# One tile's tail of a selective scan: who writes dt, when u is made, one form per state bound, three reorderings, and the input projection a chunk forward

## The chip, the core and the metric

One core of a Trainium2 chip runs the whole program in one launch. The metric is the device time of that launch in microseconds. The engines are TensorE (PE, matmuls; PEld is its weight load), VectorE (DVE), ScalarE (ACT), GpSimd (POOL) and SyncE (SP, which here only issues DMAs). All data are fp32.

## What is computed

Eight sequences of 1024 tokens with 256 features go through four blocks with residuals: a selective scan (Mamba) block, a mixture of 16 experts, a linear attention block and the mixture again. The change is in the first block and in the part of the second that is woven into it. Cut to what matters:

```
def selective_scan(x_conv, delta, A, Bm, Cm, D_param):
    def step(h, inp):
        xt, dt, bt, ct, t = inp
        dA = jnp.exp(jnp.clip(dt[..., None] * A, -10.0, 0.0))
        h = dA * h + dt[..., None] * bt[:, None, :] * xt[..., None]
        hn = jnp.clip(jnp.linalg.norm(h, axis=-1, keepdims=True), 1e-06, None)
        scale = jnp.where(hn > 10.0, 10.0 / hn, jnp.ones_like(hn))
        h = jnp.where(t % 16 == 15, h * scale, h)
        y = jnp.einsum('bn,ben->be', ct, h) + D_param * xt
        return (h, y)
...
xn = layernorm(x, in_norm_alpha, in_norm_bias)
x_in, z = jnp.split(xn @ in_proj_w.T + in_proj_b, 2, axis=-1)
x_conv = silu(causal_conv4(x_in))
Bm, Cm = jnp.split(x_conv @ x_proj_w.T + x_proj_b, 2, axis=-1)
delta = jnp.clip(softplus(x_conv @ dt_proj_w.T + dt_proj_b), 0.0001, 10.0)
y = selective_scan(x_conv, delta, -exp(A_log), Bm, Cm, D_param) * silu(z)
out = layernorm(residual + y @ out_proj_w.T + out_proj_b, norm_alpha, norm_bias)
```

There are 512 inner channels (four blocks of 128 partitions, EB = 4) with 16 states each (N = 16), so 64 state rows in a partition (ST = 64).

## The kernel before

The tokens are cut into 64 tiles of 128 (NTILES), and each tile into eight chunks of 16 tokens (NC, CH), because the states are bounded behind every sixteenth token. Each engine has its own program, written out by hand, with semaphores between them: `pipeline` calls `step(i, k, stages)` for every tile, and inside a step a loop runs over the chunks c = 0 to 7. One step works at several tiles at once: it normalises tile i+4, projects and convolves tile i+3, prepares tile i+1 for the scan, scans tile i, finishes tile i-1, routes tile i-2 and runs the experts of tile i-3. Each engine executes its own queue in order; what an instruction waits for holds up all that is behind it on its engine.

In chunk c of tile i:

- GpSimd writes the inputs of the scan of the next chunk, u times B, into the states buffer `hb` (`inputs`, L339), and the product of the chunk before with C (`product`, L331) into `prod`. Between them it does, in `extra`, u = dt times xcv in chunk 1 (L348), and larger products in chunks 4, 5 and 7.
- ScalarE squares the last states of the chunk (`squares`), writes the decays of the next chunk into PSUM (`exponentials`), takes the logarithm and the exponential of the norms (`norms`, the factor `nf`), and spreads over the chunks 64 activations on dt (`decays`, L394) for the next tile. In chunk 0 it makes the scale of the router's norm (`route_norm`), in chunk 1 its normed rows (`route_norm2`), and in chunk 7 the softplus of the next dt (L548, L550) and the normed rows xn.
- VectorE runs one scan over 64 rows of 17 columns (L915: the first column of a row is the state carried in), two expert sums (L1004), the sum of squares (`reduce`, L923), and in `bound` two forms (L932, L934): one writes the bounded last state into the first column of the other buffer, the other bounds it in place. The scan of the next chunk waits for the first form (`st0`), GpSimd's product for the second (`hs`). Between `reduce` and `bound` stands other work that differs by chunk; in chunk 0 that is the router's row statistics (L937, L940, L943), the clip of dt (L1078), and o1 (L1082, the scaled residual).
- TensorE multiplies by the experts in every chunk (L684), sums the products of two chunks over the states (L658), and has the projections: in chunk 1 the transposes of xn (L721), in chunk 2 the output projection (L730) and the first half of the input projection (L736), in chunk 4 the convolution (L750), in chunk 6 B, C and dt.
- SyncE issues the loads of x and of the broadcast B and C, each behind a wait in one queue.

After the 64 tiles, attention and the second mixture follow on the other engines; GpSimd is idle there.

The lines of the old `dt` on VectorE, which take the softplus from ScalarE and hand it to GpSimd and back to ScalarE:

```
TS(dtt[:, e, :], F0[:, e * P:(e + 1) * P], b_dt[:, e:e + 1], 40.0, ALU.add, ALU.min)   # chunk 7, VectorE, four times
act(dtt[:], dtt[:], ACT.Exp); act(dtt[:], dtt[:], ACT.Ln, bias=1.0)                    # chunk 7, ScalarE
TS(dt[:], dtt[:], 1e-4, 10.0, ALU.max, ALU.min)                                        # next chunk 0, VectorE
TT(u[1 - k][:], dt[:], xcv[1 - k][:], ALU.mult)                                        # chunk 1, GpSimd
```

## Time and profile before

| | |
|---|---|
| median of 3 runs | 4514.08 us (4511.81 to 4515.91) |
| profiled execution | 4514.84 us, span 4512.8 us |
| mean granted TensorE clock | 0.987 of full |
| busy, share of the span | PE 94%, PEld 66%, DVE 80%, ACT 68%, POOL 57% |
| scans | 512 (64 tiles of 8), 2.423 us each |

The span runs from the first to the last instruction of the profiled execution; its own time has some 2 us more around it. Busy shares are means over stages with different limits: GpSimd has work only in the first two thirds of the span. In the rows below a time is counted from the start of the span, and an entry in square brackets is the time for which the engine stood idle before the instruction, with what ended it.

### The profile page before, as it was taken

The numbers are of one execution on the slowest core, as the hardware profiler recorded it, in microseconds if no ns is written. First come the engines' busy times: TensorE is split into PE (matmuls) and PEld (weight loads), VectorE is DVE, ScalarE is ACT, GpSimd is POOL, SyncE is SP. The second block draws the span as 40 slices with busy tenths as digits, with TensorE's granted clock in tenths as the row PEclk, the third lists the DMA queues.
The fourth block names the chain that finished last, engine by engine and source line by source line (L and its number), as shares of the span: only waits on it lengthen the run. The fifth ranks groups of instructions, "written<-read, shape, count | busy, mean of one in ns | idle before, by whom it ended". The sixth has DMA issues, their size and how long they took to land.

```text
span 4512.8 us, 79944 instructions
## 1 busy us (share of the span) xinstructions
PE 4253.3 (94%) x22592; PEld 2960.7 (66%) x22592; DVE 3632.4 (80%) x9610; ACT 3057.9 (68%) x8912; POOL 2588.5 (57%) x1284
## 2 busy tenths in 40 slices
PE   5899999999999999999999999988999999999999
PEld 4777777777777777777777777644444444444444
DVE  3899999999999999999999999855656657566666
ACT  5898888888888888888888888834333332333321
POOL 3988888888888888888888888930000000000000
PEclk8999999999999999999999999999999999999999
DMA  2111111111111111111111111100000000000000
GB/s 101 58 51 62 49 58 53 57 54 57 54 57 54 57 54 57 54 57 54 56 53 54 54 56 55 55 30 22 6 16 16 6 16 6 16 16 7 6 7 10
DMA packets 91560, 187.49 MB, mean 42 GB/s; under 512 B 16160, under 2 KB 58016, under 8 KB 90912
## 3 DMA queue, kind: packets, MB, share of 16 engines
q1 hardware_dynamic: 90272, 180.78, 12.2%
q10 hardware_dynamic: 1152, 5.14, 0.3%
q8 instruction: 56, 0.92, 0.1%
q14 instruction: 80, 0.66, 0.0%
HBM read 168.05 MB, written 17.83 MB: 41 GB/s over the span
## 4 chain that ended last, share of the span: by engine, by line
PE 49%; issue 19%; DVE 18%; POOL 11%; ACT 2%; DVEq 1%; POOLq 0%; DMA 0%; SPq 0%; ACTq 0%
PE ps L684 24%; POOL prod L331 6%; DVE macc L1004 6%; PE ps L658 4%; PE ps L808 3%; POOL hb L339 3%; PE ps L736 2%; PE ps L730 2%; PE ps L750 2%; PE ps L773 2%; PE ps L790 2%; POOL xcv L355 1%; DVE dtt L1189 1%; PE ps_dA L808 1%; PE ps L758 1%
## 5 line engine op out<-in xcount | busy, mean ns | idle before, releaser
L684 PE MATMUL ps<-w_x,mxT 128*128 128x512 f32 x4096 | 1933.7, 601 | 69.6 <-DVE macc L1004 69.6
L1004 DVE SCALAR_TENSOR_TENSOR macc<-ps,gate,macc 128x256 f32<-128x256 f32 x2048 | 977.6, 477 | 498.0 <-PE ps L684 410.0
L915 DVE TENSOR_TENSOR_SCAN hb<-ps_dA,hb 128x1088 f32<-128x1088 f32 x512 | 1240.7, 2423 | 107.4 <-POOL hb L339 99.1
L331 POOL TENSOR_TENSOR prod<-hb,cbc 128x1024 f32<-128x1024 f32 x512 | 1123.1, 2194 | 248.9 <-DVE hb L934 243.5
L339 POOL TENSOR_TENSOR hb<-u,bbc 128x1024 f32<-128x1024 f32 x512 | 1202.0, 2348 | 75.1 <-POOL prod L331 70.9
L394 ACT ACTIVATE zr<-dt,aneg 128x128 f32<-128x128 f32 x4096 | 1240.8, 388 | 1.3 <-DVE dt L1078 1.0
L684 PEld LDWEIGHTS ps<-w_x,mxT 128*128 128x128 f32 x4096 | 727.5, 191 | 739.3 <-issue 604.0
L658 PEld LDWEIGHTS ps<-prod,ident 128*128 128x128 f32 x8192 | 947.5, 192 | 151.9 <-POOL prod L331 91.4
L658 PE MATMUL ps<-prod,ident 128*128 128x128 f32 x8192 | 965.4, 276 | 41.0 <-POOL prod L331 41.0
L403 ACT ACTIVATE ps_dA<-zr 128x1024 f32<-128x1024 f32 x512 | 518.3, 1012 | 0.0
L410 ACT ACTIVATE sq<-hb 128x64 f32<-128x64 f32 x512 | 157.9, 308 | 219.9 <-DVE hb L915 217.4
L450 ACT ACTIVATE ex<-lgt,ms 128x16 f32<-128x16 f32 x128 | 38.4, 300 | 355.1 <-DVE ms L952 355.1
L750 PEld LDWEIGHTS ps<-xin,dcw 128*128 128x128 f32 x2048 | 240.7, 193 | 35.0 <-issue 28.2
L773 PE MATMUL ps<-xcv,w_dt 128*128 128x128 f32 x2048 | 252.3, 283 | 0.0
L773 PEld LDWEIGHTS ps<-xcv,w_dt 128*128 128x128 f32 x2048 | 240.1, 196 | 13.2 <-issue 13.2
L750 PE MATMUL ps<-xin,dcw 128*128 128x128 f32 x2048 | 241.9, 277 | 5.7 <-DVE xin L1120 5.7
L932 DVE SCALAR_TENSOR_TENSOR hb<-ps_dA,hb 128x64 f32<-128x64 f32 x480 | 126.1, 263 | 41.7 <-ACT ps_dA L420 38.6
L416 ACT ACTIVATE nrl<-nrs 128x4 f32<-128x4 f32 x512 | 101.8, 199 | 67.8 <-DVE nrs L923 66.2
L424 ACT ACTIVATE ms<-mmv 128x1 f32<-128x1 f32 x128 | 25.9, 203 | 178.2 <-DVE mmv L940 178.2
L736 PE MATMUL ps<-xnT,w_in 128*128 128x128 f32 x1024 | 131.3, 284 | 10.4 <-ACT xnT L522 10.4
L736 PEld LDWEIGHTS ps<-xnT,w_in 128*128 128x128 f32 x1024 | 130.1, 200 | 14.9 <-ACT xnT L522 11.6
L808 PE MATMUL ps<-zr,prod 128*128 128x512 f32 x288 | 135.3, 596 | 0.0
(193 smaller groups left out, 4848.3 us busy)
## 6 DMA issues: line engine op xcount, KB each, us to landing
bbc<-bcd SPq DMA_DIRECT2D x128, 512.0 KB, 3.8
cbc<-bcd SPq DMA_DIRECT2D x128, 512.0 KB, 3.7
xt<-in_x SPq DMA_DIRECT2D x128, 128.0 KB, 3.6
x2d<-macc SPq DMA_DIRECT2D x64, 128.0 KB, 1.7
out_dram<-macc SPq DMA_DIRECT2D x64, 128.0 KB, 1.7
w_x<-in_w_x ACTq DMA_DIRECT2D x1, 4096.0 KB, 12.6
hb<-x2d SPq DMA_DIRECT2D x32, 128.0 KB, 2.4
sz<-x2d SPq DMA_DIRECT2D x16, 128.0 KB, 2.2
```

Of the source, the lines that this page charges most:

```text
L331: TT(dst, states, cc, ALU.mult).then_inc(M["prodp"], 1)
L339: TT(hb[c % 2][:].rearrange("p (e n) s -> p e n s", e=EB)[:, :, :, 1:SL], u[k][:, :, t0:t0 + CH].rearrange("p e (n s) -> p e n s", n=1).br ...
L394: last = act(zr[k][:, s, :], dt[:, s // N, :], ACT.Relu, bias=10.0, scale=aneg[:, s:s + 1])
L403: act(dA3[:, :, 1:SL], zr[k][:, :, c * CH:(c + 1) * CH], ACT.Exp, bias=-10.0).then_inc(M["dA"], 1)
L658: last = mm(YP[:, h * P:(h + 1) * P], ident[:], prod[h % 2][:, n, :, :].rearrange("p e t -> p (e t)"), start=False, stop=(h == 3 and n == ...
L684: last = mm(banks[p % len(banks)][:], mxT[k][:, j, :], w_x[:, j, p * 512:(p + 1) * 512], start=(j == 0), stop=(j == KD - 1))
L736: last = mm(F0[:, m * P:(m + 1) * P], w_in[:, j, m * P:(m + 1) * P], xnT[:, j, :], start=(j == 0), stop=(j == KD - 1))
L750: last = mm(F0[:, e * P:(e + 1) * P], dcw[:, e * TAPS + t, :], xin[:, e, t:t + P], start=(t == 0), stop=(t == TAPS - 1))
L773: last = mm(F0[:, m * P:(m + 1) * P], w_dt[:, e, m * P:(m + 1) * P], xcv[k][:, e, :], start=(e == 0), stop=(e == EB - 1))
L808: last = mm(QUAD[s % 4][:], w_a[:, w, kk, j * P:(j + 1) * P], xTa[:, kk, g * TG:(g + 1) * TG], start=(kk == 0), stop=(kk == KD - 1))
L915: V.tensor_tensor_scan(states, dA, states, 0.0, ALU.mult, ALU.add).then_inc(M["scan"], 1)
L1004: STT(macc[k][:], banks[(e // 2) % len(banks)][:, (e % 2) * D:(e % 2 + 1) * D], gate[k][:, e:e + 1], macc[k][:], ALU.mult, ALU.add).then_i ...
```

## The change

Six edits in one diff. The bias of dt is no longer added on VectorE but by ScalarE, which takes four exponentials of 128 columns with a bias pointer in place of one of 512 and writes the logarithm to dt itself; the clip to 1e-4 and 10 becomes a clip of the projection before the softplus, between two columns computed once. GpSimd makes u in chunk 0. `bound` writes both places of the last state in one form of 128 columns (the two states buffers are parts of one tile now, so that one access pattern reaches both); where the carried state is also multiplied by a flag (chunk 7 of every second tile) the two forms stay. ScalarE writes the factor for each of the 64 rows. In VectorE's chunks 0, 1 and 3 the order is changed: o1 ahead of the aggregate of the row statistics, the sum of squares ahead of the gate product (L1090), the sum of squares ahead of the router's maximum. The transposes of xn, ScalarE's copies of them and the first half of the input projection each come a chunk earlier.

```
-        hb = [sb(f"hb{k}", [P, ST, SL]) for k in range(2)]
+        HS = ST * SL
+        hbt = sb("hbt", [P, 2 * HS + 2 * CH])
+        hb = [hbt[:, k * HS:(k + 1) * HS].rearrange("p (a s) -> p a s", s=SL) for k in range(2)]
+        ends = (hbt[:, CH:CH + 2 * (HS - CH)].rearrange("p (k r) -> p k r", k=2)[:, ::-1, 0:(ST - 1) * SL + 1:SL],
+                hbt[:].rearrange("p (k r) -> p k r", k=2)[:, :, 0:(ST - 1) * SL + 1:SL])
...
+        dt_hi, dt_lo = (sb(n, [P, EB]) for n in ("dt_hi", "dt_lo"))
...
-        nf = trio[:, ST * SL + 16:ST * SL + 16 + EB]
+        nf = trio[:, ST * SL + 16:ST * SL + 16 + ST]
...
@@ GpSimd, extra @@
-                if c == 1 and "G" in stages:
-                    g.wait_ge(M["dt"], AHEAD + i + 2)
+                if c == 0 and "G" in stages:
+                    g.wait_ge(M["ldt"], AHEAD + i + 2)
                     g.wait_ge(M["xcv"], AHEAD + i + 2)
                     TT(u[1 - k][:], dt[:], xcv[1 - k][:], ALU.mult).then_inc(M["u"], 1)
...
@@ ScalarE, norms @@
-                act(nf, nrl[:], ACT.Exp, scale=-0.5, bias=math.log(10.0)).then_inc(M["ne"], 1)
+                act(nf.rearrange("p (e n) -> p e n", e=EB), nrl[:].rearrange("p (e n) -> p e n", n=1)
+                    .broadcast_to([P, EB, N]), ACT.Exp, scale=-0.5, bias=math.log(10.0)).then_inc(M["ne"], 1)
...
@@ ScalarE, step: from chunk 1 to chunk 0, behind route_norm @@
+                    if c == 0 and F:
+                        a.wait_ge(M["xnT"], AHEAD + i + 3)
+                        a.wait_ge(M["z"], AHEAD + i + 2)
+                        for j in range(KD):
+                            act(xnT[:, j, :], F0[:, j * P:(j + 1) * P], ACT.Identity, bias=be_in[:, j:j + 1],
+                                scale=ga_in[:, j:j + 1]).then_inc(M["xnTs"], 1)
...
@@ ScalarE, step, chunk 7 @@
-                            act(dtt[:], dtt[:], ACT.Exp).then_inc(M["edt"], 1)
+                            for e in range(EB):
+                                last = act(dtt[:, e, :], dtt[:, e, :], ACT.Exp, bias=b_dt[:, e:e + 1])
+                            last.then_inc(M["edt"], 1)
                             a.wait_ge(M["edt"], AHEAD + i + 3)
-                            act(dtt[:], dtt[:], ACT.Ln, bias=1.0).then_inc(M["ldt"], 1)
+                            a.wait_ge(M["u"], AHEAD + (i + 2 if G_ else 0))
+                            act(dt[:], dtt[:], ACT.Ln, bias=1.0).then_inc(M["ldt"], 1)
...
@@ TensorE, step: from chunk 1 to chunk 0, ahead of the sum of quarter 3 @@
+                    if c == 0 and F:
+                        pe.wait_ge(M["xn"], AHEAD + i + 3)
+                        pe.wait_ge(M["dtb"], AHEAD + (i + 2) * EB)
+                        for j in range(KD):
+                            last = nc.tensor.transpose(F0[:, j * P:(j + 1) * P], xn[:, j * P:(j + 1) * P], ident[:])
+                        last.then_inc(M["xnT"], 1)
                     if c == 0 and B:
                         sum_states(i - 1, 3)
...
@@ TensorE, step: from chunk 2 to chunk 1, ahead of route() @@
+                            pe.wait_ge(M["xnTs"], AHEAD + (i + 3) * KD)
+                            for m in range(EB):
+                                for j in range(KD):
+                                    last = mm(F0[:, m * P:(m + 1) * P], w_in[:, j, m * P:(m + 1) * P],
+                                              xnT[:, j, :], start=(j == 0), stop=(j == KD - 1))
+                            last.then_inc(M["xi"], 1)
...
@@ VectorE, scan @@
-                v.wait_ge(M["st0"], AHEAD + q)
+                v.wait_ge(M["hs"], AHEAD + q)
...
@@ VectorE, bound @@
+                if isinstance(top, float):
+                    STT(ends[c % 2], nf.rearrange("p (k m) -> p k m", k=1).broadcast_to([P, 2, ST]), top,
+                        cur[:, :, CH:SL].rearrange("p m k -> p k m").broadcast_to([P, 2, ST]), ALU.min, ALU.mult).then_inc(M["hs"], 1)
+                    return
...
@@ VectorE, chunk 0 @@
-                    route_norm1(i - 2, x1b[k][:])
-                if G_:
-                    v.wait_ge(M["ldt"], AHEAD + i + 2)
-                    v.wait_ge(M["zr"], AHEAD + i + 1)
-                    v.wait_ge(M["u"], AHEAD + i + 1)
-                    TS(dt[:], dtt[:], 1e-4, 10.0, ALU.max, ALU.min).then_inc(M["dt"], 1)
+                    route_norm0(i - 2, x1b[k][:])
                 if B:
                     v.wait_ge(M["xr"], AHEAD + i * 16)
                     v.wait_ge(M["x1"], AHEAD + i - 1)
                     STT(oo[:], xt[1][:], r1b[1 - k][:], ob_row[:], ALU.mult, ALU.add).then_inc(M["o1"], 1)
+                if X_:
+                    route_norm1(i - 2)
                 end(0)
...
@@ VectorE, chunk 1, ahead of the gate product, and chunk 3, behind the sum lgt @@
+                halfway(1)
...
+                    route_logits(i - 2, F1)
                 halfway(3)
+                if X_:
+                    route_scores(i - 2)
...
@@ VectorE, chunk 7 @@
-                        TS(dtt[:, e, :], F0[:, e * P:(e + 1) * P], b_dt[:, e:e + 1], 40.0, ALU.add, ALU.min)\
+                        TS(dtt[:, e, :], F0[:, e * P:(e + 1) * P], dt_hi[:, e:e + 1], dt_lo[:, e:e + 1], ALU.min, ALU.max)\
                             .then_inc(M["dtb"], 1)
...
@@ VectorE, once @@
+            for bound_of, x in ((dt_hi, 10.0), (dt_lo, 1e-4)):
+                TS(bound_of[:], b_dt[:], -1.0, math.log(math.expm1(x)), ALU.mult, ALU.add)
```

`route_norm0` is the first instruction of the old `route_norm1` (the row statistics, L937) and `route_norm1` the rest of it.

## Rows read from the trace of the kernel before

**Rows 1.** Busy time by stretch: us of PE, PEld, DVE, ACT, POOL (instructions), clock, DMA.

```profile
1000.00:2000.00 1000.00, 966.96 (x6336) 769.82 (x6335) 924.65 (x2244) 886.13 (x2662) 889.75 (x440) 1.00 0.17 55
```

**Rows 2.** The chain that ended last, whole span, by engine.

```profile
PE 49%; issue 19%; DVE 18%; POOL 11%; ACT 2%; DVEq 1%; POOLq 0%; DMA 0%; SPq 0%; ACTq 0%
```

**Rows 3.** Waits from 1000 to 2000 us: us in total, times, longest.

```profile
DVE hb L915 <- POOL hb L339: 32.6, 66, 0.8
...
PE ps L684 <- DVE macc L1004: 19.0, 22, 0.9
```

**Rows 4.** VectorE in order of time, chunks 7 to 3: start, us, instruction.

```profile
1021.95 0.45 DVE L994 TENSOR_TENSOR selp<-ex,rest 128x16 f32<-128x16 f32 x1
...
1022.75 0.26 DVE L934 SCALAR_TENSOR_TENSOR hb<-ps_dA,hb 128x64 f32<-128x64 f32 x1
...
1026.54 0.40 DVE L937 BATCH_NORM_STATS2 mst<-x1b 128x6 f32<-128x256 f32 x1
...
1027.42 0.65 DVE L1078 TENSOR_SCALAR dt<-dtt 128x512 f32<-128x512 f32 x1
1027.99 0.47 DVE L1082 SCALAR_TENSOR_TENSOR oo<-xt,r1b,ob_row 128x256 f32<-128x256 f32 x1
1028.38 0.26 DVE L932 SCALAR_TENSOR_TENSOR hb<-ps_dA,hb 128x64 f32<-128x64 f32 x1
1028.56 0.26 DVE L934 SCALAR_TENSOR_TENSOR hb<-ps_dA,hb 128x64 f32<-128x64 f32 x1
...
1033.78 2.42 DVE L915 TENSOR_TENSOR_SCAN hb<-ps_dA,hb 128x1088 f32<-128x1088 f32 x1
...
1039.68 2.42 DVE L915 TENSOR_TENSOR_SCAN hb<-ps_dA,hb 128x1088 f32<-128x1088 f32 x1 [0.80 <-POOL hb L339]
...
1043.24 0.18 DVE L950 MAX8 mx<-lgt 128x8 f32<-128x16 f32 x1 [0.16 <-DVE lgt L947]
...
1045.61 0.26 DVE L934 SCALAR_TENSOR_TENSOR hb<-ps_dA,hb 128x64 f32<-128x64 f32 x1
```

**Rows 5.** GpSimd in order of time, chunks 0 and 1.

```profile
1025.45 2.33 POOL L339 TENSOR_TENSOR hb<-u,bbc 128x1024 f32<-128x1024 f32 x1 [0.17 <-POOL prod L331]
1028.98 2.20 POOL L331 TENSOR_TENSOR prod<-hb,cbc 128x1024 f32<-128x1024 f32 x1 [1.20 <-DVE hb L934]
1031.36 2.34 POOL L339 TENSOR_TENSOR hb<-u,bbc 128x1024 f32<-128x1024 f32 x1 [0.17 <-POOL prod L331]
1033.65 1.27 POOL L348 TENSOR_TENSOR u<-dt,xcv 128x512 f32<-128x512 f32 x1
```

**Rows 6.** All engines in order of time, an early tile's chunk 0.

```profile
118.45 2.34 POOL L339 TENSOR_TENSOR hb<-u,bbc 128x1024 f32<-128x1024 f32 x1 [0.17 <-POOL prod L331]
...
119.02 2.06 DVE L1078 TENSOR_SCALAR dt<-dtt 128x512 f32<-128x512 f32 x1
```

**Rows 7.** ScalarE in order of time, chunks 0 and 1.

```profile
1025.38 0.32 ACT L410 ACTIVATE sq<-hb 128x64 f32<-128x64 f32 x1 [1.30 <-DVE hb L915]
...
1028.10 1.86 ACT L394 ACTIVATE zr<-dt,aneg 128x128 f32<-128x128 f32 x6
...
1031.23 0.31 ACT L410 ACTIVATE sq<-hb 128x64 f32<-128x64 f32 x1 [0.77 <-DVE hb L915]
...
1032.85 0.21 ACT L416 ACTIVATE nrl<-nrs 128x4 f32<-128x4 f32 x1 [0.39 <-DVE nrs L923]
...
1033.30 0.79 ACT L522 ACTIVATE xnT<-ps,be_in,ga_in 128x128 f32<-128x128 f32 x2
```

**Rows 8.** TensorE in order of time, chunk 2.

```profile
1035.69 1.95 PE L736 MATMUL ps<-xnT,w_in 128*128 128x128 f32 x16
```

**Rows 9.** VectorE's groups by form, whole span: busy us, mean ns.

```profile
L1004 DVE SCALAR_TENSOR_TENSOR macc<-ps,gate,macc 128x256 f32<-128x256 f32 x2048 | 977.6, 477 | 498.0 <-PE ps L684 410.0 <-issue 6.5 <-DVE macc L1004 1.8
L934 DVE SCALAR_TENSOR_TENSOR hb<-ps_dA,hb 128x64 f32<-128x64 f32 x512 | 135.2, 264 | 0.0
...
L989 DVE TENSOR_SCALAR ms<-ms 128x1 f32<-128x1 f32 x128 | 34.4, 269 | 2.4
```

More of the change, by code:

```diff
@@ L134, in rows_of @@
             per = bufs[0].shape[1] * bufs[0].shape[2] // D
-            return bufs[t // per][:].rearrange("p a b -> p (a b)")[:, (t % per) * D:(t % per + 1) * D]
+            return bufs[t // per][:, :, :].rearrange("p a b -> p (a b)")[:, (t % per) * D:(t % per + 1) * D]
         def x_rows(n):
@@ L156, in build @@
         s_settle, s_passed = sig("s_settle"), sig("s_passed")
-        dve_m = ("st1", "mv1", "vp", "den", "sx1", "nx", "keep", "xib", "zb", "xcc", "bcv", "dtb", "dt", "scan", "nr",
-                 "st0", "hs", "yg", "o1", "o2", "st3", "mv3", "vc3", "se3", "r3", "o3", "o4")
+        dve_m = ("st1", "mv1", "vp", "den", "sx1", "nx", "keep", "xib", "zb", "xcc", "bcv", "dtb", "scan", "nr",
+                 "hs", "yg", "o1", "o2", "st3", "mv3", "vc3", "se3", "r3", "o3", "o4")
         act_m = ("xn", "carry", "lnp", "r1", "qs", "xnTs", "ez", "lz", "ss", "ex", "lx", "sx", "edt", "ldt", "zr", "dA", "sq", "nl",
@@ L390, in decays @@
                 if lo == 0:
-                    a.wait_ge(M["dt"], AHEAD + i + 1)
+                    a.wait_ge(M["ldt"], AHEAD + i + 1)
                     a.wait_ge(M["dA"], AHEAD + (i - 1) * NC)
@@ L518, in step @@
                                 act(history, ends, ACT.Identity, scale=carry[:, bass.ds(kept, 1)]).then_inc(M["carry"], 1)
-                            a.wait_ge(M["xnT"], AHEAD + i + 3)
-                            a.wait_ge(M["z"], AHEAD + i + 2)
-                            for j in range(KD):
-                                act(xnT[:, j, :], F0[:, j * P:(j + 1) * P], ACT.Identity, bias=be_in[:, j:j + 1],
-                                    scale=ga_in[:, j:j + 1]).then_inc(M["xnTs"], 1)
                         if X_:
@@ L716, in step @@
                     if c == 1:
-                        if F:
-                            pe.wait_ge(M["xn"], AHEAD + i + 3)
-                            pe.wait_ge(M["dtb"], AHEAD + (i + 2) * EB)
-                            for j in range(KD):
-                                last = nc.tensor.transpose(F0[:, j * P:(j + 1) * P], xn[:, j * P:(j + 1) * P], ident[:])
-                            last.then_inc(M["xnT"], 1)
                         if X_:
@@ L725, in step @@
                             route(i - 2, k, F1)
-                    if c == 2:
-                        if B:
-                            pe.wait_ge(M["yg"], AHEAD + i)
-                            for e in range(EB):
-                                last = mm(YP[:, 0:D], yg[:, e, :], w_out[:, e, :], start=(e == 0), stop=(e == EB - 1))
-                            last.then_inc(M["op"], 1)
                         if F:
@@ L738, in step @@
                             last.then_inc(M["xi"], 1)
+                    if c == 2:
+                        if B:
+                            pe.wait_ge(M["yg"], AHEAD + i)
+                            for e in range(EB):
+                                last = mm(YP[:, 0:D], yg[:, e, :], w_out[:, e, :], start=(e == 0), stop=(e == EB - 1))
+                            last.then_inc(M["op"], 1)
                         if X_:
@@ L912, in scan @@
                 v.wait_ge(M["bt"], AHEAD + q + 1)
-                v.wait_ge(M["st0"], AHEAD + q)
-                states = cur[:].rearrange("p a b -> p (a b)")
+                v.wait_ge(M["hs"], AHEAD + q)
+                states = cur.rearrange("p a b -> p (a b)")
                 V.tensor_tensor_scan(states, dA, states, 0.0, ALU.mult,
@@ L943, in route_norm1, with route_logits, route_scores @@
                 TS(ms[:, 13:14], mmv[:, 0:1], -1.0, None, ALU.mult).then_inc(R["nmm"], 1)
-            def route_scores(n, k, bank):
+            def route_logits(n, bank):
                 v.wait_ge(R["lg"], AHEAD + n + 1)
                 TT(lgt[:], bank[:, D:D + X], rb_row[:], ALU.add).then_inc(R["lgb"], 1)
+            def route_scores(n):
                 v.wait_ge(R["lgb"], AHEAD + n + 1)
@@ L1186, in step @@
                     v.wait_ge(M["dtp"], AHEAD + i + 3)
-                    v.wait_ge(M["dt"], AHEAD + (i + 2 if G_ else 0))
+                    v.wait_ge(M["ldt"], AHEAD + (i + 2 if G_ else 0))
                     for e in range(EB):
-                        TS(dtt[:, e, :], F0[:, e * P:(e + 1) * P], b_dt[:, e:e + 1], 40.0, ALU.add, ALU.min)\
+                        TS(dtt[:, e, :], F0[:, e * P:(e + 1) * P], dt_hi[:, e:e + 1], dt_lo[:, e:e + 1], ALU.min, ALU.max)\
                             .then_inc(M["dtb"], 1)
@@ L1308, in slot @@
                         v.wait_ge(A["x3"], AHEAD + r + 1)
-                        route_norm1(r + NTILES, x3_rows(r))
+                        route_norm0(r + NTILES, x3_rows(r))
+                        route_norm1(r + NTILES)
                     if p == 5:
-                        route_scores(r + NTILES, r % 2, M0)
+                        route_logits(r + NTILES, M0)
+                        route_scores(r + NTILES)
                     if p >= 6:
```

16 lines of the change are left out of this document (7 added, 9 removed).

## The prediction

> **What bounds the kernel now.** I read the busy shares by stretch first, then the waits, then one tile on each engine in order of time. From about 75 to 2970 us the kernel scans 64 tiles of eight chunks; only that stretch is changed in a way that matters. There TensorE is busy 967 of 1000 us [rows 1], which looks like the bound, and the chain that ended last puts 49% on PE [rows 2]. The waits speak against it: PE waits for VectorE's expert sums once in each tile, 19 us in 22 tiles, and the scan waits for GpSimd's products 32.6 us in 66 places, three a tile [rows 3]. VectorE never waits for PE in this list, so PE's share of the chain is work that ends level with something else.
>
> The loop that sets the period runs over VectorE and GpSimd. I write h for the moment when VectorE has bounded the states of chunk 7 (1022.75 + 0.26 = 1023.01 [rows 4]). GpSimd then does the product of chunk 7 and the input of chunk 1 (its end is 1025.45 + 2.33 = 1027.78, h + 4.77) and stands still 1.20 us until VectorE has bounded chunk 0 at 1028.82, h + 5.81 [rows 4, 5]. From 1028.98 on it is busy without a gap: product 0, input 2, then u (1.27 us), product 1, input 3. Scan 2 starts at 1033.78, h + 10.77. Scan 3 starts at 1039.68, h + 16.67, after 0.80 us of waiting for input 3, which u has pushed back [rows 4, 5]. Then VectorE needs until 1045.61 + 0.26 = 1045.87 for chunk 3, and GpSimd's four back-to-back chunks lead to the next scan 7. What shortens h to scan 3, chunk 3, or chunk 7's end shortens the tile; the rest has cover.
>
> **The change, part by part.**
>
> *dt leaves VectorE.* The instruction removed took 0.65 us in this tile [rows 4]. But most of that was waiting. In an early tile it ran while GpSimd was in a product: GpSimd from 118.45 to 120.79, dt from 119.02 to 121.08, 2.06 us long [rows 6]. In this tile it ended at 1028.07 and GpSimd's input at 1027.78 [rows 4, 5]. Both times VectorE's end is 0.29 us behind GpSimd's. The selp subtraction of two SBUF tiles also stretches, to 0.45 us for 16 columns [rows 4]. So some VectorE forms can't run beside GpSimd. [...]
>
> o1 (L1082) reads two SBUF tiles. Before, it started at 1027.99 in GpSimd's pause and took 0.47 us [rows 4]. After, dt is gone and o1 goes straight behind the row statistics (their end is 1026.54 + 0.40 = h + 3.93; h + 4.06 after, since h comes some 0.1 us sooner against scan 0, below). That is in the middle of GpSimd's input 1. Nothing shows o1 there; below is its plain 0.47 us (end h + 4.53), above is a wait behind GpSimd. I take the wait, and dt's 0.29 us behind the input's end: o1 ends at h + 5.05. Chunk 0's end then keeps what followed dt less o1, with the aggregate and its negation now behind o1, 0.65 us in all with the bound: about h + 5.7 instead of 5.81. Of the 0.65 us removed, 0.1 is left.
>
> *u in chunk 0.* GpSimd starts u at h + 4.73 at once and no longer in chunk 1. Its inputs are ready: ACT writes dt in chunk 7, and ACT has 1.30 us to spare before chunk 0's squares [rows 7]. Queued behind u are product 0 and input 2. With u's 1.27 us, and 0.28 in which o1 has the port, product 0 starts at h + 6.3 instead of 5.97. From product 0's start to input 2's end was 1031.36 + 2.34 - 1028.98 = 4.72 us [rows 5], so scan 2 can start at h + 11.1, where it was 10.77. In return product 1 follows input 2 directly, and input 3 is done 4.7 us after it, before VectorE asks for it: scan 3 comes 5.05 us behind scan 2 (1039.68 - 0.80 - 1033.78 = 5.10 before, less 0.05 for the bound).
>
> *The input projection, a chunk forward.* PE has its wait before chunk 2 to hold these 16 matmuls (1.95 us as recorded [rows 8]); 0.86 us a tile of it shows [rows 3], the rest was the time up to it. Cost nothing; uncovered, the 1.95 us would only matter if PE became the bound. Its transposes now stand in PE's queue before the sum of quarter 3, waiting for xn. ACT's four short exponentials instead of one long delay xn by at most 4 x 0.31 = 1.24 us (six like forms took 1.86 [rows 7]); the 1.30 us of ACT's pause takes that. SyncE's reload of the xt buffer waits for xn too and is needed chunks later. ACT's two copies, 0.79 us [rows 7], are now in chunk 0, ahead of the squares of chunk 1. ACT fell free at 1031.23 - 0.77 = h + 7.45 [rows 7]; o1 ahead of the aggregate adds some 0.95 (from h + 4.06 to 5.05), the copies 0.75 (records overlap a little): the squares start at h + 9.15, where they were at 8.22. From squares to the logarithm was 1032.85 - 0.39 - 1031.23 = 1.23 us without the wait that the reordered gate product (behind the sums now) takes away, and from there to scan 2 was 0.93 [rows 4, 7], less 0.1 for the bound. So ACT lets scan 2 start at h + 11.2, a little behind GpSimd's 11.1. I take 11.2, and scan 3 at h + 16.25: 0.42 us gained.
>
> *One form per bound.* Two forms of 64 columns become one of 128. By form, 64 columns take 264 ns and 256 take 477 [rows 9], so 128 take about 335 ns as an estimate. The pair's second form began 0.18 us behind the first and ended at 0.44 [rows 4], so GpSimd is released 0.1 us sooner. The scan, which now waits for its direct predecessor, starts at about the old distance (within 0.05). It is bounded by 264 ns (one old form) and 528 (two, nothing overlapped). Gains 0.1 at chunk 3's end and 0.1 at chunk 7's, where every other tile keeps the old pair: 0.15 on average. ACT writing 64 factors instead of 4 costs it under 0.1 us, hidden behind VectorE's fillers except near chunk 6, where GpSimd's slack hides it.
>
> *Sums reordered in chunk 3:* the reduction fills the 0.16 us before the maximum [rows 4]: 0.12 gained. *dtt's second pointer:* a form with two pointers takes 269 ns for one column [rows 9]; the extra (nothing to 0.27 each) first eats the wait for GpSimd that makes up most of selp's 0.45 us [rows 4]. I take nothing.
>
> **Sum.** 0.42 + 0.15 + 0.12 = 0.69, with the gate product's order some 0.03: 0.72 us a tile, over 62 full tiles 45 us. The profiled execution took 4514.84 us (span 4512.8 and 2.0 around it); 4514.84 - 45 = 4470, and the median lies 0.8 below the profiled one: **4469 us**.
>
> **Rivals.**
>
> *o1 loses the port to u (slower).* If GpSimd goes from input 1 into u without letting VectorE in, o1 ends behind u: h + 6.0 + 0.29 = 6.3. The aggregate, ACT's norm steps and the squares come 1.25 us later still, scan 2 at h + 12.45, scan 3 at 17.5 instead of 16.67: 0.83 lost, 0.27 gained, 0.5 a tile with rounding, 31 us: 4545. It decides from an end of o1 at about h + 5.75. For it: GpSimd's records of input and u touch without a gap [rows 5]. Against: VectorE has then waited 0.7 us; in every row it got in within 0.3 us of GpSimd's end, but GpSimd was pausing each time. [...]
>
> *o1 isn't held at all.* It ends at h + 4.53, ACT and GpSimd both allow scan 2 at 10.77, scan 3 at 15.82: 0.85 + 0.27 = 1.1 a tile, 70 us: 4444. Rows 4 to 6 speak against it.
>
> *PE sets the period, as the chain says.* Then moving 16 matmuls off the part behind the wait pays at once; it can't give more than PE's idle 33 of 1000 us [rows 1], 1.5 us in each of some 22 tiles, 93 us over 62: 4421. The missing waits of VectorE for PE speak against it.
>
> *The bound's form is dear.* At 528 ns it is 0.2 us over my estimate at three places of the loop: 0.6 of the 0.72 gone, 7 us left: 4507, the change not measurable.
>
> **Numbers.** Chances: forecast 0.50 (4455 to 4485 with its own terms), port lost 0.20, not held 0.12, PE 0.08, dear bound 0.10. About 0.2% (9 us) is what a measurement tells from nothing. Faster: 0.50 + 0.12 + 0.08, less 0.02 for a weak forecast, 0.68; same 0.12; slower 0.20. The range 4430 to 4545 takes in the forecast, the dear bound, most of the unheld case and half of the lost port: a little over 0.8.
>
> **What would show it.** o1 long (about 1 us) and ending just behind input 1; u in chunk 0, a little long; no wait of scan 3 for GpSimd, a wait of scan 2 instead; squares of chunk 1 no longer waiting for the scan; bounds of 0.33 us; selp still ending with GpSimd. Wrong if o1 ends behind u, if ACT's chunk 0 runs later than h + 9.5, or if VectorE starts to wait for PE in chunk 4 (the convolution), where both come level.

## The result, and the profile after

The changed kernel takes 4598.22 us (median of 4 runs, 4595.94 to 4605.61) where the kernel before takes 4514.05: 1.019 of it, 95% interval 1.0172 to 1.0207. That is 84 us slower; the forecast was 4469, 45 us faster. The profiled execution took 4597.08 us (span 4595.0).

What answers to [rows 1] says that every engine works less in the same time, so no engine has become a new bound (busy us of PE, PEld, DVE, ACT, POOL, then clock and DMA):

```profile
1000.00:2000.00 1000.00, 947.02 (x6124) 753.48 (x6125) 893.87 (x1989) 877.53 (x2641) 865.78 (x427) 0.99 0.17 54
```

What answers to [rows 3], the waits of the same stretch (us in total, times, longest), has lost the scan's wait for GpSimd (32.6 us) and gained another:

```profile
POOL prod L338 <- DVE hbt L942: 94.6, 76, 2.7
...
DVE hbt L926 <- issue: 38.2, 11, 3.6
...
PE ps L729 <- ACT xn L500: 29.9, 22, 2.6
...
ACT xn L500 <- issue: 23.5, 11, 2.2
```

Eleven times, once for every second tile, the scan waits about 3.5 us, at most 3.6, for nothing that a semaphore shows ("issue" is time in which the engine waited for nothing that the profile shows). Over the whole span it is 93.4 us in 27 places. Where it is, VectorE's and ScalarE's rows in order of time tell:

```profile
995.89 0.33 DVE L947 SCALAR_TENSOR_TENSOR hbt<-ps_dA,carry,hbt 128x64 f32<-128x64 f32 x1
996.13 0.26 DVE L948 SCALAR_TENSOR_TENSOR hbt<-ps_dA,hbt 128x64 f32<-128x64 f32 x1
999.97 2.42 DVE L926 TENSOR_TENSOR_SCAN hbt<-ps_dA,hbt 128x1088 f32<-128x1088 f32 x1 [3.58 <-issue]
...
997.23 0.49 ACT L453 ACTIVATE macc<-x1b,ms 128x256 f32<-128x256 f32 x1
999.96 0.60 ACT L500 ACTIVATE xn<-xt,sc 128x256 f32<-128x256 f32 x1 [2.24 <-issue]
```

L947 and L948 are the pair of bounds that only the odd tile has, the last of the loop's body; L926 is the first instruction of the next iteration. VectorE's steady loop holds two tiles and runs 28 times, so it jumps back 27 times: the 27 waits. (ScalarE's runs 27 times and jumps back 26 times.) The page's part on DMA queues has one line that moved with it (packets, MB, share), first of the kernel before, then of the changed one:

```profile
q14 instruction: 80, 0.66, 0.0%
```

```profile
q14 instruction: 345, 2.83, 0.2%
```

The extra 265 packets, of 8192 bytes each, are 9.8 for each jump, and the trace has them through the whole loop: 256 of the 345 come between 400 and 2790 us. In before, none comes between 398 and 2798 us. The author's reading is that the code of the loop is loaded again at every jump back, which it was not before; the first four experiments test it.

TensorE loses by it too. Of some tiles the stretches behind the stall look like this (PE is the first busy number, its granted clock stands before the last two):

```profile
1091.60:1093.60 2.00, 0.22 (x1) 0.00 (x0) 0.03 (x1) 0.11 (x1) 1.86 (x2) 1.00 0.11 36
...
1099.60:1101.60 2.00, 0.35 (x1) 0.00 (x0) 1.98 (x2) 2.00 (x8) 1.83 (x2) 1.00 0.00 0
1101.60:1103.60 2.00, 1.60 (x12) 1.61 (x13) 1.59 (x4) 1.97 (x7) 1.92 (x1) 0.83 0.01 4
1103.60:1105.60 2.00, 2.00 (x9) 1.81 (x9) 1.87 (x2) 2.00 (x9) 1.74 (x1) 0.50 0.01 4
1105.60:1107.60 2.00, 2.00 (x5) 0.90 (x4) 1.72 (x4) 1.59 (x5) 1.83 (x2) 0.82 0.00 0
```

TensorE stood nearly still twice, and then its clock is granted at 0.50 for 3.4 us (1102.9 to 1106.3); chunk 2 of that tile takes 7.3 us instead of 5.6. Of 18 iterations in the middle of the loop (tiles 20 to 55) 4 have such a chunk 2, always in the first of their two tiles.

### The profile page after: what moved, and what is told of

The parts are those of the page before. It is cut to its first block, busy times and chain, and to the rows that moved or that the text cites. A ratio compares the mean times of both kernels' runs of the same rounds, so it can differ in the third digit from the quotient of the medians.

```text
span 4595.0 us, 79591 instructions
## 1 busy us (share of the span) xinstructions
PE 4282.3 (93%) x22592; PEld 2982.5 (65%) x22592; DVE 3622.4 (79%) x9068; ACT 3113.6 (68%) x9104; POOL 2603.0 (57%) x1284
## 4 chain that ended last, share of the span: by engine, by line
PE 53%; DVE 16%; issue 16%; ACT 12%; POOL 1%; DVEq 1%; ACTq 0%; DMA 0%; SPq 0%; POOLq 0%
PE ps L695 24%; PE ps L669 7%; ACT zr L401 7%; PE ps L761 5%; DVE macc L1022 4%; PE ps L819 3%; PE ps L741 3%; PE ps L748 2%; PE ps L801 2%; DVE dtt L1206 2%; DVE xcv L1157 1%; DVE zt L1169 1%; PE ps L702 1%; PE ps_dA L819 1%; PE ps_dA L801 1%
## 5 line engine op out<-in xcount | busy, mean ns | idle before, releaser
L926 DVE TENSOR_TENSOR_SCAN hbt<-ps_dA,hbt 128x1088 f32<-128x1088 f32 x512 | 1240.7, 2423 | 160.1 <-issue 93.4
L338 POOL TENSOR_TENSOR prod<-hbt,cbc 128x1024 f32<-128x1024 f32 x512 | 1121.6, 2191 | 306.7 <-DVE hbt L942 261.1
L346 POOL TENSOR_TENSOR hbt<-u,bbc 128x1024 f32<-128x1024 f32 x512 | 1207.5, 2358 | 75.1 <-POOL prod L338 71.1
L669 PEld LDWEIGHTS ps<-prod,ident 128*128 128x128 f32 x8192 | 969.1, 196 | 66.8 <-issue 57.1
L669 PE MATMUL ps<-prod,ident 128*128 128x128 f32 x8192 | 980.5, 279 | 3.9 <-POOL prod L338 3.7
L417 ACT ACTIVATE sq<-hbt 128x64 f32<-128x64 f32 x512 | 159.6, 312 | 197.7 <-DVE hbt L926 192.3
L942 DVE SCALAR_TENSOR_TENSOR hbt<-ps_dA,hbt 128x128 f32<-128x128 f32 x480 | 180.2, 375 | 35.8 <-ACT ps_dA L426 29.8
L729 PE MATMUL ps<-ident,xn 128*128 128x128 f32 x128 | 29.9, 318 | 108.9 <-ACT xn L500 108.8
```

Source lines behind the costliest of these rows:

```text
L338: TT(dst, states, cc, ALU.mult).then_inc(M["prodp"], 1)
L346: TT(hb[c % 2].rearrange("p (e n) s -> p e n s", e=EB)[:, :, :, 1:SL], u[k][:, :, t0:t0 + CH].rearrange("p e (n s) -> p e n s", n=1).broad ...
L669: last = mm(YP[:, h * P:(h + 1) * P], ident[:], prod[h % 2][:, n, :, :].rearrange("p e t -> p (e t)"), start=False, stop=(h == 3 and n == ...
L926: V.tensor_tensor_scan(states, dA, states, 0.0, ALU.mult, ALU.add).then_inc(M["scan"], 1)
```

## The experiments

**Where the code lies.** A packet holds 128 instructions, 64 of its 8192 bytes for each, as shifted_128 shows below: with 128 instructions more on each of the two engines the queue moves 347 packets, with none more 345. In the compiled programs VectorE's loop is 374 instructions long before and 355 after, ScalarE's 328 and 336: each is under three packets, and whether it touches three or four depends on where it begins. The author's theory is that a loop which touches four is loaded again. Four kernels move the loops without touching the work:

```diff
             head_start(v, (M, dve_m), (R, dve_x), (A, dve_a))
+            for _ in range(50):
+                v.sem_inc(s_settle, 1)
...
             head_start(a, (M, act_m), (R, act_x), (A, act_a))
+            for _ in range(70):
+                a.sem_inc(s_passed, 1)
```

> The changed kernel with 50 more increments of a semaphore that nobody waits on at the head of VectorE's program and 70 at the head of ScalarE's; all work is unchanged, only where the loop's code begins and ends is moved. An instruction is 64 bytes, the instruction queue's packets in the trace are 8192 bytes, so a packet holds 128 instructions; VectorE's loop is 355 instructions long (2.77 packets), ScalarE's 336 (2.63). Theory code (the loop's back edge, not the work, took the time): the waits put down to issue at the first instruction of an iteration (3.6 us x 27 on VectorE, 2.3 us x 26 on ScalarE) are gone, the instruction queue moves about 80 packets instead of 345, and the time is 4598 less 27 to 28 iterations x 3.6 us = 97 to 100 us, so 4490 to 4505, under the 4514 of the kernel before. Rival work (the loss is the changed work: the bound form, the port, the earlier projection): pads ahead of the loop change nothing, 4598 within 9.

> The changed kernel with the 50 increments on VectorE alone. Theory code: VectorE's 3.6 us at the back edge is gone, ScalarE's 2.3 to 2.8 us stay; ScalarE comes back about 2 us too late for the square and the next exponentials, so of 3.6 us an iteration 1 to 2 are won, 27 times: 4545 to 4570, and about 200 packets on the instruction queue. Rival: the two engines' reloads cost each other (they share a queue), then nearly all is won with one of them gone: under 4520. Rival work: 4598 within 9.

> The changed kernel with the 70 increments on ScalarE alone. Theory code: VectorE's 3.6 us at the back edge stays and is the longer of the two, so little is won: 4580 to 4598, about 200 packets. Rival (the two reloads share a queue and cost each other): VectorE's stall falls to about 2 us, 4545 to 4560. Rival work: 4598 within 9.

> The kernel before with 40 increments of a semaphore that nobody waits on at the head of VectorE's and of ScalarE's program, so that each loop (374 and 328 instructions) begins and ends 0.31 packet later. Theory code: the loops of before lie, with the same unseen offset that the kernel's loaded code has, within three packets each, and moved so within four: the stall of 3 to 4 us at each of 27 to 28 back edges shows up with no work changed, 4514 plus 80 to 110 = 4595 to 4625, and some 345 packets. Rival work: 4514 within 9.

Measured: place_both 4520.09 us (1.0013 of before, 1.0004 to 1.0022), place_dve 4546.43 (1.0068), place_act 4620.66 (1.0233), before_displaced 4646.16 (1.0292). With both loops placed the instruction queue is back at 80 packets and no wait for issue is left at L930, the scan. 78 of the 84 us were the place of the code. The expectation, 4490 to 4505, had counted every stall in full; from scan to scan, against place_both, the changed kernel's 28 iterations lose 89 us in the chunk where the stall lies, win back 17 in the next, and lose 8 in the slow chunks 2. The same stall put into the unchanged kernel costs 132 us, more than the 80 to 110 expected: from 1000 to 2000 us the scan waits for issue 45.8 us in 21 places, up to 4.0 each, and TensorE's clock falls to a mean of 0.977 from 0.987. place_dve kept 210 packets, 130 over 80 for 26 waits of ScalarE, and place_act 215, 135 for 27 of VectorE, all on the one queue q14: five packets an engine and jump. place_act was expected at 4580 to 4598 and came out above the changed kernel: with only VectorE stalled, the 7.3 us chunk 2 is in 14 of 18 iterations instead of 4. The expectation had left TensorE's clock out. In place_dve the slow chunk 2 is in 10 of these 18, and its whole loss lies in that chunk: from scan to scan, all the other chunks of the 28 iterations together differ from place_both by under 1 us.

Last, a shift by a whole packet:

> The changed kernel with 128 increments at the head of VectorE's and of ScalarE's program, one packet of the instruction queue: the loops begin and end at the same place within a packet as in the changed kernel, though 128 instructions later. Theory code (the place within the packet counts): the stalls stay, 345 packets or some more, 4598 within 9. Rival (any pad ahead of the loop helps, by the time it takes or by where the code lies in memory as a whole): as place_both, 4520 within 9.

Measured: 4598.94 us, 347 packets. The two packets more come in the first 60 us, 4 for the changed kernel's 2. From 2900 us on each has 59, and, counted back from the end of the span, every one of the changed kernel's has one of shifted_128 within 1.7 us; in place_both, with 50 and 70 increments, only 9 of the 59 have one within 2 us. So 128 instructions are one packet, and the place within the packet counts, not the pad. No trace shows where the loaded code lies, but as an estimate all programs fit one offset between 0.38 and 0.47 packet added to the compiled places (begin and end of the loop in packets, counted from the program's head; touched with 0.42 added):

```
                   VectorE          touches   ScalarE          touches   reloaded
before             4.617 to  7.531     3       7.969 to 10.523     3      neither
changed            4.305 to  7.070     4       8.219 to 10.836     4      both
place_both         4.695 to  7.461     3       8.766 to 11.383     3      neither
before_displaced   4.930 to  7.844     4       8.281 to 10.836     4      both
shifted_128        5.305 to  8.070     4       9.219 to 11.836     4      both
```

**The forecast's steps, one undone at a time.** place_both is now the changed kernel without its accident, and it gains nothing: 4520 against 4514.6. From scan to scan (medians of tiles 20 to 55) chunks 2 and 6 became shorter, 5.58 us for 5.91 and 5.52 for 5.90, but chunks 1, 4 and 7 longer, 5.19 for 5.00, 5.49 for 5.19 and 6.21 for 5.83. Its rows of the tile that answers to [rows 4, 5], VectorE and then GpSimd:

```profile
1023.00 1.36 DVE L1210 TENSOR_SCALAR dtt<-ps,dt_hi,dt_lo 128x128 f32<-128x128 f32 x4
...
1024.45 0.17 DVE L1016 TENSOR_TENSOR selp<-ex,rest 128x16 f32<-128x16 f32 x1
...
1024.80 0.38 DVE L946 SCALAR_TENSOR_TENSOR hbt<-ps_dA,hbt 128x128 f32<-128x128 f32 x1
1025.21 2.42 DVE L930 TENSOR_TENSOR_SCAN hbt<-ps_dA,hbt 128x1088 f32<-128x1088 f32 x1
...
1029.16 1.10 DVE L1099 SCALAR_TENSOR_TENSOR oo<-xt,r1b,ob_row 128x256 f32<-128x256 f32 x1
1030.18 0.17 DVE L960 BATCH_NORM_AGGREGATE mmv<-mst 128x2 f32<-128x6 f32 x1
1030.38 0.15 DVE L963 TENSOR_SCALAR ms<-mmv 128x1 f32<-128x1 f32 x1
1030.45 0.37 DVE L946 SCALAR_TENSOR_TENSOR hbt<-ps_dA,hbt 128x128 f32<-128x128 f32 x1
1030.96 2.42 DVE L930 TENSOR_TENSOR_SCAN hbt<-ps_dA,hbt 128x1088 f32<-128x1088 f32 x1
...
1036.19 2.42 DVE L930 TENSOR_TENSOR_SCAN hbt<-ps_dA,hbt 128x1088 f32<-128x1088 f32 x1
...
1039.92 0.42 DVE L1119 TENSOR_TENSOR oo<-oo,ps 128x256 f32<-128x256 f32 x1 [0.28 <-PE ps L750]
...
1041.25 0.37 DVE L946 SCALAR_TENSOR_TENSOR hbt<-ps_dA,hbt 128x128 f32<-128x128 f32 x1
1041.75 2.42 DVE L930 TENSOR_TENSOR_SCAN hbt<-ps_dA,hbt 128x1088 f32<-128x1088 f32 x1
...
1027.61 2.36 POOL L346 TENSOR_TENSOR hbt<-u,bbc 128x1024 f32<-128x1024 f32 x1 [0.17 <-POOL prod L338]
1029.94 1.45 POOL L355 TENSOR_TENSOR u<-dt,xcv 128x512 f32<-128x512 f32 x1
1031.35 2.19 POOL L338 TENSOR_TENSOR prod<-hbt,cbc 128x1024 f32<-128x1024 f32 x1
```

The scan no longer waits for GpSimd, but starts 0.50 to 0.51 us behind the form's start, where it started 0.39 to 0.40 behind the pair's; and the output projection is late for L1119. GpSimd waits for VectorE's form, as it did before, though less. From 1000 to 2000 us (us in total, times, longest), first before, then place_both:

```profile
POOL prod L331 <- DVE hb L934: 82.8, 64, 1.7
```

```profile
POOL prod L338 <- DVE hbt L946: 61.7, 55, 1.4
...
DVE oo L1119 <- PE ps L750: 6.7, 22, 0.3
DVE xcv L1161 <- PE ps L763: 6.4, 22, 0.3
```

Four kernels follow, each place_both with one thing different. In this and all later kernels the increments keep both loops within three packets (two_forms and its variants, whose VectorE loop has 370 instructions, take 13 or 12 there instead of 50), and the instruction queue moves 80 or 81 packets:

```diff
two_forms        -                if isinstance(top, float):
                 -                    STT(ends[c % 2], nf..., top, cur..., ALU.min, ALU.mult).then_inc(M["hs"], 1)
                 -                    return
filler, chunk 2  +                end(2)
                                  TS(sc[:, 8:9], mv[:, 2, 1:2], D / (D - 1.0), 1e-19, ALU.mult, ALU.max)...
                 -                end(2)
u_back           -                if c == 0 and "G" in stages:
                 +                if c == 1 and "G" in stages:
projection_back  transposes and xnT's copies in chunk 1, the matmuls behind the output projection in chunk 2
```

> As place_both (the changed kernel, code placed), but with the two forms per bound of before (next chunk's start first, then this chunk's last states; the signal on the second). In place_both's trace the scan starts 0.50 to 0.51 us behind the start of the single form (1035.68 to 1036.19, 1041.25 to 1041.75, 1047.38 to 1047.88, 1052.88 to 1053.39), in the trace of before 0.39 to 0.40 behind the start of the first of two (1045.44 to 1045.84, 1050.64 to 1051.03). Theory A (VectorE sets the period now, and the scan pays for waiting on the instruction right before it): chunks 0 to 5 win 0.11 each, 0.66 us a tile, 62 tiles, 41 us: 4470 to 4490 against 4520 of place_both. Rival B (GpSimd, signalled 0.18 us later, is the bound again): the scan's wait for GpSimd, 32.6 us in 22 tiles in before and about 0 in place_both, comes back, and the time stays at 4510 to 4525.

> As place_both, with the single form, but one small VectorE instruction that each chunk has anyway is put between the form and the scan: in chunk 0 the negative mean of the router's norm, in 2 the variance, in 3 the negative maximum, in 4 the copy of r1, in 5 the match and replace, in 7 the gate; chunk 1 has none, chunk 6 has three already. Theory A: the 0.14 us between the form's end and the scan is a wait for the form's signal, and five chunks hide about 0.11 of it behind work that is only moved: 0.55 us a tile, 34 us, 4480 to 4495. Rival: the distance is the form's own length (0.375), and an instruction in between only adds its own 0.07 to 0.1: the time stays at 4520 within 9, or rises. Rival B (GpSimd sets the period): 4520 within 9.

> As place_both, with u's multiplication back in chunk 1 on GpSimd, behind the input of chunk 2. The prediction gave its move 0.42 us a tile; if that stands, u back in chunk 1 costs 26 us: 4540 to 4550, and the scan of chunk 3 waits for GpSimd again (0.80 in before). Rival: in place_both GpSimd waits for VectorE's form 61.7 us in 22 tiles, 2.8 us a tile, so that it has time for u wherever it stands: 4520 within 9.

> As place_both, with the transposes of xn, the copies of xnT and the input projection back in the chunks in which they were before. The prediction put the move at no cost: 4520 within 9. Rival: the projection moved ahead of the output projection makes that late; VectorE waits in place_both 0.28 us for the output projection's bank and 0.31 us for the convolution's (6.7 and 6.4 us in 22 tiles), 0.6 us a tile: back in its place 4480 to 4500.

Measured: two_forms 4522.87, filler 4501.79, u_back 4522.12, projection_back 4518.48 us. Only filler won, 18 of the 34 us expected. projection_back made chunk 2 0.39 us shorter and chunk 4 0.41 longer, where VectorE now waits longer for the convolution:

```profile
DVE xcv L1161 <- PE ps L763: 15.5, 22, 0.8
```

Theory A on two_forms failed, and its rows show why: the scan still waited for the form right before it.

```profile
1077.56 0.26 DVE L947 SCALAR_TENSOR_TENSOR hbt<-ps_dA,hbt 128x64 f32<-128x64 f32 x1
1077.73 0.26 DVE L948 SCALAR_TENSOR_TENSOR hbt<-ps_dA,hbt 128x64 f32<-128x64 f32 x1
1078.13 2.42 DVE L930 TENSOR_TENSOR_SCAN hbt<-ps_dA,hbt 128x1088 f32<-128x1088 f32 x1
```

The second form ends at 1077.99, the scan begins 0.14 us later. In before the scan waits for the first of the pair alone, and began 0.21 us behind the second's start (1028.56 [rows 4]), ahead of its end at 1028.82:

```profile
1028.77 2.42 DVE L915 TENSOR_TENSOR_SCAN hb<-ps_dA,hb 128x1088 f32<-128x1088 f32 x1
```

So the undoing had been incomplete; the next kernels put the old wait back, alone and with more:

```diff
                 v.wait_ge(M["bt"], AHEAD + q + 1)
-                v.wait_ge(M["hs"], AHEAD + q)
+                v.wait_ge(M["st0"], AHEAD + q)
...
o1's kernels, chunk 0
                 if B:
                     STT(oo[:], xt[1][:], r1b[1 - k][:], ob_row[:], ALU.mult, ALU.add).then_inc(M["o1"], 1)
-                if X_:
-                    route_norm1(i - 2)        (now ahead of o1)
```

> As two_forms, and the scan waits for the first of the two forms again, as in before, not for the second that stands right before it. In two_forms the scan started 0.56 to 0.57 us behind the first form's start, in place_both 0.51 behind the single form's, in before 0.39 to 0.40. Theory A (the scan pays some 0.13 us for waiting on the instruction right before it): 0.39 to 0.40 again in chunks 0 to 5, 0.17 us a chunk under two_forms, 1.0 us a tile if nothing takes it back: down to 4460; filler kept 18 us of 34 that were worked out for it, and by that half 4485 to 4500. Rival: the other bounds of these chunks (TensorE's banks for the output projection and the convolution, GpSimd's input) take all of it back: 4515 to 4525 with the distance at 0.40.

> As two_forms_own_wait, with o1 (two operands in SBUF, 1.09 us in place_both against 0.475 in before) behind the router's norm in chunk 0, last before the bound. In place_both o1 ends 0.2 to 0.3 us behind the end of GpSimd's input of chunk 1 (1029.96) wherever it starts, and the aggregate and the negative mean follow it; behind them it would end at the same time and the form start 0.2 to 0.27 us earlier: 62 x 0.2 = 12 us under two_forms_own_wait. Rival: chunk 1's scan end is set by ScalarE's exponentials or GpSimd's input 2 (scan of chunk 2 at 11.0 us behind the bound of chunk 7 in place_both and in projection_back alike), and the 0.2 us is waited out there: no change within 9.

> As two_forms_own_wait, with the input projection back in its chunks; what is left of the change is dt on ScalarE, u in chunk 0 and the norm sums' order. Theory A: bounds at 0.39 to 0.40 and the output projection no longer late (chunk 2 took 5.61 in place_both, 5.19 in projection_back): the forecast's own 0.5 to 0.7 us a tile less those waits that projection_back showed in chunk 4 (5.93 against 5.47): 4475 to 4500. Rival (the chunks only trade time with each other because TensorE, busy 967 of 1000 us, or GpSimd's chain sets the tile): within 9 of two_forms_own_wait.

> As filler, with o1 behind the router's aggregate, last before the form. In filler o1 ends at 1070.28, 0.28 us behind GpSimd's input (1067.64 + 2.36), and the form starts at about the same time, since only the aggregate stands between; so at most 0.1 us a tile is won, 6 us: 4494 to 4502. Rival: chunk 1's end is set by ScalarE or GpSimd: 4502 within 9.

Measured: 4505.96 (0.9977), 4490.83 (0.9941), 4495.00 (0.9954) and 4484.55 us (0.9930). The distance was 0.40 again:

```profile
1070.94 0.26 DVE L947 SCALAR_TENSOR_TENSOR hbt<-ps_dA,hbt 128x64 f32<-128x64 f32 x1
1071.10 0.27 DVE L949 SCALAR_TENSOR_TENSOR hbt<-ps_dA,hbt 128x64 f32<-128x64 f32 x1
1071.34 2.42 DVE L930 TENSOR_TENSOR_SCAN hbt<-ps_dA,hbt 128x1088 f32<-128x1088 f32 x1
```

two_forms_own_wait won 17 us under two_forms, not the 60 of Theory A, and missed the 4485 to 4500 expected; the rest is waited out elsewhere. two_forms_own_wait_o1 won another 15 where 12 were expected. filler_o1 won 17 us under filler where 6 at most were expected: little of it in chunk 0, most in chunk 2, where filler's wait for the output projection is gone (in the even tiles 5.17 us for that chunk, median of the scans' starts, against 5.40). two_forms_own_wait_o1 also shows something that the forecast had as a rival. In the even tile, VectorE and GpSimd:

```profile
1065.83 1.59 DVE L1098 SCALAR_TENSOR_TENSOR oo<-xt,r1b,ob_row 128x256 f32<-128x256 f32 x1
...
1063.56 2.36 POOL L346 TENSOR_TENSOR hbt<-u,bbc 128x1024 f32<-128x1024 f32 x1
1065.86 1.28 POOL L355 TENSOR_TENSOR u<-dt,xcv 128x512 f32<-128x512 f32 x1
```

o1 starts only 0.09 us ahead of the input's end (1065.92), and u gets the port, that is, it goes first and o1 waits once more; what the two engines share, and the author calls the port, no trace shows. o1 ends at 1067.42, 0.28 us behind u's end. In place_both o1 had been waiting 0.8 us when the input ended, and u was the one held (1.45 instead of 1.27 us). In two_forms_own_wait_o1 itself o1 got in wherever it came 0.27 us or more ahead of the input's end.

**What was still open.**

> As filler_o1, with the input projection back in its chunks. The projection back won 11 us with the two forms and their own wait (4506 to 4495) and 2 us with the single form (4520 to 4518.5). Theory (with the scan no longer held by the form, the output projection's delay in chunk 2 shows): 4470 to 4480. Rival: o1's move has already taken that gain (chunk 2 at 5.17 in filler_o1 against 5.61): 4484 within 9.

> As filler_o1_projection_back, with u back in chunk 1 as well. If the forecast's main step holds once VectorE doesn't hold the scans, u in chunk 1 costs up to its 0.42 us a tile, 10 to 26 us over filler_o1_projection_back. Rival: GpSimd still has time enough before chunk 3 (it waited 2.8 us a tile for VectorE in place_both): within 9 of it.

> As filler_o1, with dt's lower clamp a constant (-40) in place of the second per-partition pointer; the clamp at 1e-4 is left out by that. Four forms at 0.402 us (1.36 in a row) should be at 0.341 (1.12) again, as in before. Theory (VectorE holds chunk 7): 0.24 us a tile, 15 us: 4465 to 4475. Rival, the forecast's own (the sum hides it: chunk 7 ends by what else it waits for): 4484 within 9.

```diff
-   TS(dtt..., dt_hi[:, e:e + 1], dt_lo[:, e:e + 1], ALU.min, ALU.max)
+   TS(dtt..., dt_hi[:, e:e + 1], -40.0, ALU.min, ALU.max)
```

Measured: 4472.93 us (0.9908, 0.9892 to 0.9925), 4495.96 (0.9957) and 4475.08 (0.9911). All three theories held, the last at the edge of its range: the projection is worth 12 us, u's move 23, the second pointer 9.5. filler_o1_projection_back does all of the reference's work and beats both kernels, by 0.9% and 2.7%. Its rows, VectorE and then GpSimd:

```profile
1055.44 0.26 DVE L952 SCALAR_TENSOR_TENSOR hbt<-ps_dA,hbt 128x64 f32<-128x64 f32 x1
...
1060.35 0.59 DVE L1107 SCALAR_TENSOR_TENSOR oo<-xt,r1b,ob_row 128x256 f32<-128x256 f32 x1
1060.87 0.37 DVE L946 SCALAR_TENSOR_TENSOR hbt<-ps_dA,hbt 128x128 f32<-128x128 f32 x1
1061.15 0.14 DVE L965 TENSOR_SCALAR ms<-mmv 128x1 f32<-128x1 f32 x1
1061.37 2.42 DVE L930 TENSOR_TENSOR_SCAN hbt<-ps_dA,hbt 128x1088 f32<-128x1088 f32 x1
...
1066.84 2.42 DVE L930 TENSOR_TENSOR_SCAN hbt<-ps_dA,hbt 128x1088 f32<-128x1088 f32 x1 [0.98 <-POOL hbt L346]
...
1071.80 2.42 DVE L930 TENSOR_TENSOR_SCAN hbt<-ps_dA,hbt 128x1088 f32<-128x1088 f32 x1
...
1060.62 1.45 POOL L355 TENSOR_TENSOR u<-dt,xcv 128x512 f32<-128x512 f32 x1
1062.04 2.19 POOL L338 TENSOR_TENSOR prod<-hbt,cbc 128x1024 f32<-128x1024 f32 x1
```

## Why the prediction was wrong

**The step that failed** is one that the working doesn't have: it prices each instruction that the change adds, removes or moves, and takes for granted that the loop as a whole is issued as before. The change shortens VectorE's code and lengthens ScalarE's, both loops came to touch four packets instead of three (with the offset estimated above), and 27 jumps back cost 78 us (4598.2 to 4520.1), by the stalls themselves and by TensorE's lower clock behind some of them (granted in the mean 0.980, in place_both 0.988). No row of before could price it, since there none of the 80 packets came between 398 and 2798 us. At 128 instructions a packet the compiled program has before's loop on VectorE 2.92 packets long, with less than a tenth of a packet to spare. Why a loop that touches four is loaded again no run shows; the runs show when it was.

Without it, 4520 is still 51 us from 4469. By the forecast's own steps:

- **dt leaves VectorE, o1 takes its wait:** right. o1 was to end at h + 5.05; in place_both h is 1024.80 + 0.38 = 1025.18 and o1 ends at 1030.26, h + 5.08, 0.29 us behind GpSimd's input, after 1.10 us where it took 0.47 before. Of the 0.65 us little is left, as forecast. What the step missed is that the aggregate behind o1 need not wait there: o1 last is worth 17 us beside the single form and 15 beside the pair.
- **u in chunk 0:** right step by step: u at h + 4.76 (4.73 forecast), product 0 at h + 6.17 (6.3), scan 2 at h + 11.01 (11.1 to 11.2). Scan 3 came at h + 16.57 instead of 16.25, so little of the 0.42 was left. In filler_o1_projection_back, with h = 1055.70, the four are h + 4.92, 6.34, 11.14 and 16.10, scan 2 waits for GpSimd as forecast, and u's move is worth 23 us of the 26 that 62 x 0.42 gives.
- **Input projection "at no cost":** wrong. Ahead of the output projection it makes that 0.28 us late in chunk 2. Undoing it in place_both moves nothing (4518.5), since chunk 4 then waits for the convolution, 0.7 us a tile for 0.3; with the form's wait hidden it is worth 11 to 12 us.
- **One form per bound:** mis-sized, and more by the wait than by the form. The form takes 376 ns, not 335. "At about the old distance (within 0.05)" was 0.50 to 0.51 instead of 0.39 to 0.40: 0.11 in most chunks instead of a gain of 0.15 a tile. The rival priced the form at 528 ns and missed this as well. Hiding it behind a small instruction is worth 18 us.
- **Second pointer "nothing":** wrong by 9.5 us. Four forms take 1.36 us in a row where they took 1.12, and selp's stretch, which was to absorb it, went away by itself (0.17 us in place_both): chunk 7 became 0.38 us longer, about these 0.24 and the form's 0.11.
- **Sums of chunk 3:** right, and small: from scan to bound chunk 3 became 0.13 us shorter, and the form's wait took 0.11 of it back.

So most of the 51 us can be put down to the form's wait, the order around o1 and the projection: hidden or undone in that order they gave 18 + 17 + 12 = 47, and the kernel stood at 4473, 4 us from the forecast. The split is not unique. The parts act on one another (the projection alone gave 2), the second pointer's 9.5 us are left out of it, and filler also puts small instructions behind the form that before had ahead of its pair. That the number was nearly met in the end is therefore in part luck, and it does not make the forecast right for the kernel it was made for.

**Of the rivals,** none happened in the changed kernel as a whole. The port lost to u is real, but was seen only where o1 started within 0.1 us of the input's end. That TensorE sets the period would have made the earlier projection pay, and it cost; but one sign of being wrong that the forecast named did come, VectorE's wait for the convolution in chunk 4 (from 1000 to 2000 us 6.4 us in 22 tiles of place_both, none in before). That GpSimd's loop sets the period is supported by filler_o1_projection_back; in place_both no wait of the scan for GpSimd is left and VectorE's own chain had taken its place, and undoing u or the projection alone then read as nothing, as did undoing the form while the scan still waited for it (two_forms; with the old wait put back as well it gave 14 us, 4506). What exactly keeps place_both's tile at about 45.5 us (median from scan to scan 45.48 to 45.58) through u_back, projection_back and two_forms was not settled; in place_both VectorE waits for ScalarE, TensorE and its own form by turns, 0.3 us or less each time.

## What to carry to other kernels

When an edit adds or removes instructions inside a long hardware loop, count where the loop begins and ends in the compiled program, and look at the instruction queue's packets in the profile first (here 345 for 80): here a stall at the loop's first instruction, with no semaphore behind it, was not the work's. The compiled places alone would not have told it, since the offset of 0.38 to 0.47 packet came out of the runs; the packets in the profile would. An instruction that waits for the one right ahead of it on its own engine paid for that here (0.13 to 0.14 us behind its end), even though it was next in line; let it wait for an earlier one, or put a small independent instruction between. When engines come level, undoing one part can show nothing, as with u's move (4522 against 4520 us, then 4496 against 4473); undo it again after the others are mended.

## What the runs showed of the hardware beside that

- Where by the estimated offset the loops of 328 to 374 instructions touched three packets of 128, q14 moved 80 or 81 packets; where one touched four, five more at each of its jumps (place_act 135 for VectorE's 27, place_dve 130 for ScalarE's 26; both at once 345 to 347 in all). The stall was 3.2 to 4.0 us on VectorE and 1.8 to 3.0 on ScalarE. Another instruction queue, q8, moved 56 packets of 16384 bytes in every run, none of them between 333 and 2766 us. No trace says for which engine; the changed kernel's compiled program for TensorE, 14495 instructions at the 64 bytes above, would be 56.6 such packets. By that estimate TensorE's loop of 1196 instructions was not reloaded in any run.
- The scan began 0.14 us behind the end of a form it waited for when that stood right ahead of it, and 0.03 us ahead of its end when it waited only for the one before that (1071.10 + 0.27 against 1071.34).
- o1, a VectorE form with two SBUF inputs, ended 0.29 us behind GpSimd's input, and u took 1.45 us for 1.27, where it had started 0.8 us before the input's end (place_both); where it had started 0.09 us before (two_forms_own_wait_o1), it ended 0.28 us behind u.
- The four forms of 128 columns with two per-partition pointers took 402 ns each (filler_o1), with one 342 (filler_o1_one_pointer, before).
